# Attention scores of two heads as 64-row blocks in the two halves of the TensorE array

## The diff under test

The stacked keys lose the index r. Before, head r had a 128-row tile of its own, in which the other head's 64 rows stayed zero, so each product ran over 128 rows. Now both heads lie in one tile, rows 0 to 63 and 64 to 127, each product takes 64 rows of keys and of queries, and the products of the two heads alternate. The number of products (four per unit), their columns, their banks and the transfers stay.

```diff
-        k_stack = early("k_stack", [P, K_RING, 2, 2, GROUP], F32R)
+        k_stack = early("k_stack", [P, K_RING, 2, GROUP], F32R)
...
         def k_place(i, head):
 
-            return k_stack[:, i % K_RING, head // 4, :, :]
+            return k_stack[:, i % K_RING, :, :]
...
-                    for r in range(2):
-                        bank = PS[:, 2 * (n % 2) + r, :]
-                        for key in range(2):
+                    for key in range(2):
+                        for r in range(2):
+                            bank = PS[:, 2 * (n % 2) + r, :]
+                            rows_ = slice(64 * r, 64 * r + 64)
                             first = at + key * P
                             o = bank[:, P:2 * P] if key else bank.rearrange("p (a n) -> p a n", a=2)[:, :, 0:P]
-                            last = mm(o, k_stack[:, i % K_RING, r, f, first:first + P], q_stack[:, i, f, first:at + N],
+                            last = mm(o, k_stack[rows_, i % K_RING, f, first:first + P], q_stack[rows_, i, f, first:at + N],
                                       start=True, stop=True)
                     last.then_inc(s_sc, 1)
...
-            g.memset(k_stack[:, :, :, :, :].bitcast(F32).rearrange("p s r f n -> p (s r f n)"), 0.0)
+            g.memset(k_stack[:, :, :, :].bitcast(F32).rearrange("p s f n -> p (s f n)"), 0.0)
```

## What the kernel has to compute

```python
def polynomial_attention(q, k, v, degree, is_causal):
    a = jnp.einsum('bhnd,bhmd->bhnm', q, k) ** degree      # degree 4
    if is_causal:
        a = jnp.tril(a)
    denom = jnp.sum(a, axis=-1, keepdims=True)
    return jnp.einsum('bhnm,bhmd->bhnd', a / denom, v)
```

## The kernel as it stood

| | |
|---|---|
| time, median of 3 runs | 882.61 us |
| profiled execution | 877.64 us, span 875.9 us, mean granted clock 0.875 |
| attention turns | to about 310 us of the span |
| TensorE busy | 651.0 us (74%) |
| chain that ended last | SPq L374 (issues of the stacking transfers) 9%, PE L680 below the shares that the page lists |

### Profiler output for the unedited kernel

The page is one execution under the profiler, slowest core; times in us unless marked ns, Lnnn a source line. Parts: engine busy times, 40 slices in busy tenths (PEclk is TensorE's granted clock), DMA queues, the critical chain, the costliest instruction groups (busy, mean ns, idle before and its releaser), DMA issues.

```text
span 875.9 us, 17949 instructions
## 1 busy us (share of the span) xinstructions
PE 651.0 (74%) x4273; PEld 510.6 (58%) x4273; DVE 569.0 (65%) x1369; ACT 388.9 (44%) x815; POOL 430.6 (49%) x590
## 2 busy tenths in 40 slices
PE   3977977977977435689999988888887787784330
PEld 2545454565555313578888878888787684453120
DVE  2455645645735559687778777778775679954544
ACT  2345355355355229466656666566564552000000
POOL 3132432333333018666666555564664534777774
PEclk9978978977986855699999999999999999986865
DMA  7062262063064023289999999998999983333332
GB/s 252 7 113 76 73 106 40 29 130 57 0 139 78 16 65 108 88 266 280 283 292 287 290 279 281 279 279 279 280 261 234 233 240 103 102 111 114 108 113 79
DMA packets 91225, 141.19 MB, mean 161 GB/s; under 512 B 15320, under 2 KB 64184, under 8 KB 90688
## 3 DMA queue, kind: packets, MB, share of 16 engines
q1 hardware_dynamic: 55360, 85.30, 34.7%
q0 software_dynamic: 12800, 34.62, 15.8%
q10 hardware_dynamic: 23040, 20.98, 7.3%
HBM read 103.06 MB, written 25.20 MB: 146 GB/s over the span
## 4 chain that ended last, share of the span: by engine, by line
SPq 25%; issue 19%; PE 18%; POOL 17%; DMA 11%; DVE 5%; ACT 4%; POOLq 1%; ACTq 0%; DVEq 0%
POOL yg L1592 10%; SPq L374 9%; SPq L516 7%; DMA w2b<-w_t 4%; SPq L520 4%; SPq L524 4%; PE PS L592 3%; POOL xg L1570 3%; DMA xg<-h_rows,ti 3%; PE PS L409 2%; PE PS L607 2%; PE PS L608 2%; POOL hot_s L1556 2%; DMA k_stack<-k_hi 1%; POOL ti L1579 1%
## 5 line engine op out<-in xcount | busy, mean ns | idle before, releaser
L1570 POOL DMA_INDIRECT xg<-h_rows,ti x156 | 162.4, 1041 | 130.1 <-POOL ti L1579 104.1
L807 PE MATMUL PS<-xgT,w1b 128*88 128x128 f32 x1280 | 173.7, 280 | 33.0 <-DMA w1b<-w_t 29.9
L807 PEld LDWEIGHTS PS<-xgT,w1b 128*88 128x88 f32 x1280 | 147.4, 160 | 51.5 <-issue 42.7
L1047 ACT ACTIVATE w_hi<-w2b 88x512 fp32r<-88x512 f32 x160 | 100.9, 631 | 127.9 <-DMA w2b<-w_t 121.9
L1401 DVE TENSOR_TENSOR w_lo<-w2b,w_hi 88x512 fp32r<-88x512 f32 x160 | 110.4, 690 | 72.2 <-ACT w_hi L1047 70.3
L1592 POOL DMA_INDIRECT yg<-expert_rows,ki x96 | 94.7, 987 | 37.3 <-issue 24.4
L819 PE MATMUL PS<-w_hi,hx_hi 88*128 88x256 f32 x320 | 104.1, 325 | 0.1
L1533 POOL TENSOR_SCALAR_AFFINE_SELECT s<-s 128x512 f32<-128x512 f32 x64 | 48.6, 760 | 89.7 <-ACT s L979 89.6
L1276 DVE TENSOR_TENSOR s<-s 128x768 f32<-128x768 f32 x64 | 49.3, 773 | 66.3 <-POOL s L1533 64.7
L819 PE MATMUL PS<-w_hi,hx_lo 88*128 88x256 f32 x320 | 91.0, 284 | 0.0
L819 PE MATMUL PS<-w_lo,hx_hi 88*128 88x256 f32 x320 | 90.6, 283 | 0.0
(11 more groups left out here) (176 smaller groups left out, 1100.3 us busy)
## 6 DMA issues: line engine op xcount, KB each, us to landing
w1b<-w_t SPq DMA_DIRECT2D x160, 176.0 KB
w2b<-w_t SPq DMA_DIRECT2D x160, 176.0 KB
expert_rows<-yb ACTq DMA_DIRECT2D x160, 128.0 KB
k_stack<-k_hi SPq DMA_DIRECT2D x64, 64.0 KB, 2.4
mod_row<-modulation_rows SPq DMA_DIRECT2D x4, 1024.0 KB, 5.1
q_stack<-q_hi SPq DMA_DIRECT2D x56, 64.0 KB, 2.3
xg<-h_rows,ti POOLq DMA_INDIRECT x156
q_stack<-q_lo SPq DMA_DIRECT2D x32, 64.0 KB, 2.4
```

Source lines behind the costliest of these rows:

```text
L807: last = mm(PS[0:IP, 4 + b, i * P:(i + 1) * P], w1b[:, slot, c, i * IP:(i + 1) * IP], xgT[:, b, c, :], start=(c == 0), stop=(c == EC - 1))
L1047: a(w2_hi[:, slot, :, :], w2b[:, slot, :, :], ACT.Identity).then_inc(s_w2h, 1)
L1570: g.indirect_dma_start(out=xg[:, slot, :], out_offset=None, in_=h2_dram, in_offset=bass.IndirectOffsetOnAxis(ap=index, axis=0)).then_inc(s ...
```

## On the chip

The kernel now needs 0.77% more time.

The changed kernel took 888.94 us (median of 7 runs, 887.21 to 895.79) against 883.85 us for the kernel before on the same chip (7 runs, 881.21 to 885.52). The ratio is 1.0077, 95% interval 1.0043 to 1.0111. Ratios here are formed over the runs and can differ a little from the quotient of two medians (1.0058 here). Two runs that lie over 1.5% above the fastest of their kernel count as slow and are left out of medians, ratios and ranges: 898.09 us of the kernel with both products of a head in succession and 334.57 us of the changed kernel without its expert stage, whose profile is of that run. The profiled execution took 894.26 us (span 892.5) at a mean granted clock of 0.832; the one before took 877.64 us at 0.875. The profiles thus lie 16.6 us apart where the medians lie 5.1 apart, so they serve for stages and not for the size of the loss.

What follows compares the result with a forecast made beforehand. The prediction took SyncE's queue of stacking transfers to bound each attention turn up to unit 12, then the tail with its scores. 882.6 less 2.4 (0.6 us a turn) gave about 880.3 us, range 876.5 to 884.

Steps and rivals of the forecast that it cites:

- What is left is the tail, from unit 12 to the last unit: Each attention turn: transfer issue holds things up until unit 12's scores; only after that are the scores on the path.
- The four score products of a unit from 0.68 to 0.45 us at the high clock and from 1.12 to 0.75 at the low one: Score products: a block of four falls by about a third, if the two array halves work side by side.
- The reason for a third and not a half: Score products: weight loads stay at 128 columns and take nearly as long as the products, 47.7 us against 55.6.
- 0.6 us a turn on the path, 2.4 us over four turns: Tail of each attention turn: shorter score blocks of units 12 and 14 save 0.6 us, 2.4 us over four turns.
- the sum: Whole kernel: 882.6 less 2.4, about 880.3 us.
- With less work in the array the granted clock stays low longer ... 885 us: Rival: value sums keep 1.04 us, projections slow, some 1 us a turn against the gain and more; slower 0.13.

## Review

### Why the prediction was wrong

**The main cause.** The change halved the rows of the array that work in the score products, and TensorE's granted clock then stayed at its low level of 1.2 GHz nearly all through the score stages: 0.52 to 0.57 of full where it had been 0.70 to 0.76. All other TensorE work there paid for it. The kernel took 888.94 us in place of 883.85, ratio 1.0077 (1.0043 to 1.0111). That the clock is a cause and not a symptom was shown with the expert stage left out: the changed kernel took 331.8 us; with 72 unused products over 128 rows added it took 326.9 us, 5.0 less, at a mean clock of 0.816 to 0.831 in place of 0.747 to 0.765; with the same 72 products over 64 rows it took 332.1 us at 0.762 to 0.767.

The Trainium skill, "TensorE: Matmul & The Clock Gate", in its part on the clock gate, says that the clock follows how busy TensorE has been recently. The runs here agree that it depends on recent work, but busy time alone does not decide it: in the fourth turn TensorE was busy for 97% of 21.3 us with the 64-row products added and kept the low clock, and in the kernel before the clock rose after 10.3 us at 92%. The measurement decides here.

**"What is left is the tail, from unit 12 to the last unit": the place was right.** A turn has 16 units, each the scores of one sequence for two heads. The prediction said that the issuing of the transfers that stack queries and keys bounds a turn up to unit 12. From the first score of the fourth turn to the last of these issues it took 20.8 us before and 21.0 after, although the score blocks had become shorter.

**The four score products of a unit from 0.68 to 0.45 us at the high clock and from 1.12 to 0.75 at the low one: right in size, in part by luck.** Measured were 0.45 and 0.69. The prediction made the gain depend on the two halves of the array working side by side. The traces speak for that: the four score products, 768 columns over both halves, take 0.69 us at the low level, while three unused 64-row products, also 768 columns but all in one half, took 0.94 to 0.95 us, and with 128 rows 1.00 to 1.01. They also share one PSUM bank, so this is not a clean test of the halves. The halves need not alternate: with both products of a head in succession the four took 0.69 us as well, and the next instruction began 0.62 us after their start, as with the alternating order (0.61). The reason for a third and not a half did not hold: the weight loads were taken to stay as long, and they fell too, from 47.7 to 29.6 us in all. The Trainium skill, "TensorEngine Tiling (Array Packing)", section Overview, gives up to 2 times for a depth of 64 rows or less; the traces show 1.5 to 1.6 times.

**"0.6 us a turn on the path, 2.4 us over four turns": the step that failed.** (882.6 less 2.4 is 880.2, and the sum said 880.3; nothing hangs on it.) The step took each instruction of the kernel before at the clock level it had there, the value sums and the output projection among them. At an equal clock the gain is real. From one pair of units to the next it is 3.49 us at the low level after the change (279.35 to 282.84) against 3.92 before (268.48 to 272.40), and 2.60 us at the high level (275.57 to 278.17, in the kernel with the 128-row products added and without the expert stage) against 2.82 before (72.18 to 75.00). The starts, the two pairs of the kernel before first, then that of the changed kernel:

```profile
268.48 1.12 PE L680 MATMUL PS<-q_stack,k_stack 128*128 128x256 f32 x4
...
272.40 1.12 PE L680 MATMUL PS<-q_stack,k_stack 128*128 128x256 f32 x4
```

```profile
72.18 0.68 PE L680 MATMUL PS<-q_stack,k_stack 128*128 128x256 f32 x4 [0.65 <-DMA k_stack<-k_hi]
...
75.00 0.68 PE L680 MATMUL PS<-q_stack,k_stack 128*128 128x256 f32 x4
```

```profile
279.35 0.69 PE L681 MATMUL PS<-q_stack,k_stack 64*128 64x256 f32 x4 [0.53 <-DMA k_stack<-k_hi]
...
282.84 0.69 PE L681 MATMUL PS<-q_stack,k_stack 64*128 64x256 f32 x4
```

But the changed kernel is nearly always on the low level: 3.49 us in place of the 2.82 that the kernel before had over a good part of each turn. In the fourth turn the tail from unit 12 to the output projection took 11.9 us where it had been 11.1 us, a loss of 0.8 in place of a gain of 0.6. The output projection itself, which the sum had left out altogether, then began at the low clock and took 5.96 us in place of 4.16. In the first pair of profiles the projections account for 5.5 of the 9.8 us by which the last one ended later, the score stages, from the first score to the first output projection, for 4.2.

**"With less work in the array the granted clock stays low longer ... 885 us": the rival was the truth and was held unlikely.** The prediction gave 13% to a kernel slower by over 0.3%, and even the rival's 885 us lay within 0.3% of 882.6. Its mechanism is the one measured, in the two places it named: the value sums stayed at 1.08 us, and a projection behind them slowed down. Its price, 1 us a turn against the gain and more, was too low in that execution, where the attention turns lost 9.8 us. The kernel before already showed a clock that changed level within every turn, with eight value sums at 1.04 us in one place and 0.64 us in another; a change that halves the rows of every score product had to be weighed against that first.

**What stays open.** The size of the loss is less sure than its cause. By the medians the whole kernel lost 5.1 us on one chip and 1.9 us on a second, where the ratio of the runs was 1.0009 (0.9982 to 1.0036) and so shows no sure loss; without the expert stage it lost 3.0 us, with intervals that overlap. The two profiles of the changed kernel show the attention turns ending 9.8 and 10.9 us later than in the kernel before, and the time from there to the end varied by 7 us between profiles. Why the profiles show more than the medians was not settled. Nor is it known why the clock stayed low in one turn of four with the 128-row products added, though TensorE was busy without a pause for 25.2 us there. The whole kernel with the unused products was not timed; without the expert stage it took 326.9 us against 328.9 for the kernel before, with ranges that overlap, so whether it would beat the kernel before is not known.

### What to carry to other kernels

Before cutting rows out of matmuls in a stage whose granted clock changes level, price all TensorE work of the stage and behind it at the low level, not only the instructions that change: rows of zeros that look like waste can be what lets the clock rise. Look for the two durations of one and the same instruction in the trace (here 0.64 and 1.08 us for eight value sums) to see what a lost level costs. If a late stage varies by itself by more than the change is worth (here 7 us), time the kernel without it.

### What the runs showed of the hardware

- The granted clock depended on the rows that a product runs over, and not on busy time alone: 72 added products lifted the mean clock from 0.747 to 0.765 up to 0.816 to 0.831 with 128 rows, and only to 0.762 to 0.767 with 64, though three of them took 0.95 us with 64 rows and 1.00 with 128. With the 64-row ones TensorE was busy for 97% of 21.3 us and kept the low level; in one turn with the 128-row ones it was busy for all of 25.2 us and kept it too.
- Rows whose stationary operand is zero count as work for it: in the kernel before, the 64 key rows of the other head, half of the rows of every score product, were zero (the query rows against them were those of that head), and the stage clock was 0.70 to 0.76; in the changed kernel, without these rows, 0.52 to 0.57. The new order of issue with the zero rows kept had 0.71 to 0.81.
- Four score products of 64 rows, spread over both halves of the array, take 0.69 us against 1.12 with 128 rows at 1.2 GHz and 0.45 against 0.68 at 2.4 GHz, in alternating order or with both products of a half in succession (0.69). Three products of 64 rows in one half, with as many columns, take 0.94 to 0.95 us, hardly less than with 128 rows (1.00 to 1.01); they also write one PSUM bank, and the two were not taken apart.
- With equal code the moment at which the clock rises differs between executions: the second profile of the changed kernel had output projections of 6.00, 4.93, 4.15 and 5.44 us, the first 4.16, 6.05, 5.91 and 5.96.
